# z13 and p3 in four tile positions, an x load order, six group sums on GpSimd, and filler multiplies

### What does this kernel compute?

```python
x = x + _L0_conv_ref(_gn(x), fc_w, fc_b)      # 4x4 windows, gathered, times a 16x16 matrix, restored
x = x + _L1_conv_ref(_gn(x), z2, z3, ...)

def _L1_conv_ref(z1, z2, z3, ...):
    a  = _ln(jnp.transpose(z1, (0, 2, 3, 1)), ln1_w, ln1_b)
    b_ = _ln(jnp.transpose(z2, (0, 2, 3, 1)), ln2_w, ln2_b)
    c  = _ln(jnp.transpose(z3, (0, 2, 3, 1)), ln3_w, ln3_b)
    z12 = _lin(a, l1_w, l1_b) * jax.nn.sigmoid(_lin(a, g1_w, g1_b))
    z13 = _lin(a, l2_w, l2_b) * jax.nn.sigmoid(_lin(a, g2_w, g2_b))
    p2 = _lin(b_, l3_w, l3_b) * jax.nn.sigmoid(_lin(b_, g3_w, g3_b))
    p3 = _lin(c, l4_w, l4_b) * jax.nn.sigmoid(_lin(c, g4_w, g4_b))
    t1 = jnp.einsum('bikc,bkjc->bijc', p2, z12)
    t2 = jnp.einsum('bikc,bjkc->bjic', p3, z13)
    z = t1 + t2
    z = jax.nn.sigmoid(_lin(a, g5_w, g5_b)) * _lin(_ln(z, ln5_w, ln5_b), l5_w, l5_b)
    return jnp.transpose(jax.nn.elu(z), (0, 3, 1, 2))
```

### Which lines change?

x loads 5 and 6 are issued before the fourth z2 load and no longer behind it. The units of z13 and p3 are turned as eight 64-row transposes into two banks, copied to one of three buffers, and projected by 16 matmuls of 64 x 64 stationary elements at four positions of the array; ScalarE copies the next unit before the sigmoid. In triangle 2 GpSimd sums groups 8 to 13 in a buffer of its own (five additions) and VectorE joins that to its sum; 13 multiplies of the identity by itself go into a bank that nobody reads. The first scaling of z reads the reciprocal directly, the last output addition is VectorE's, and the last two steps are stored one by one.

```diff
@@ -91,7 +91,7 @@
 QPX = QJ * C
-STORE_STEPS = 2
+STORES = [*((k, 2) for k in range(0, STEPS - 2, 2)), (STEPS - 2, 1), (STEPS - 1, 1)]
 SCALE_FIRST = 11
@@ -264,6 +264,7 @@
         u_p, u_v, u_e, u_r, u_low, u_o = (sem(f"update_{w}") for w in ("product", "gated", "exp", "relu", "lower", "out"))
+        u_last, pool_sum = sem("update_last_out"), sem("sum_added_by_pool")
         chain_s = sem("dve_chain")
@@ -274,7 +275,7 @@
-        P_AMONG_X = [0, 1, 5]
+        P_AMONG_X = [0, 1, 7]
@@ -355,6 +356,14 @@
+        def by_halves(unit):
+            return set_of(unit) in (Z13, P3)
+        def turned_ap(unit):
+            return g5_out[unit % 3] if by_halves(unit) else aT[unit % 2]
         def p2_out(unit):
@@ -377,6 +386,8 @@
         LATE_GROUPS = 3
+        POOL_SUMS = range(8, NTRI - 2)
+        pool_total = aT[1]
@@ -458,11 +469,14 @@
                     sp.dma_start(up_g[q], sg5_d[:, q * QPX:(q + 1) * QPX]).then_inc(up_gl[q], 16)
-                for k in range(0, STEPS, STORE_STEPS):
-                    sp.wait_ge(u_o, k + STORE_STEPS)
-                    part = up_o[k // QSTEPS][:, k % QSTEPS * BANK:(k % QSTEPS + STORE_STEPS) * BANK]
-                    sp.dma_start(out[:, k * BANK:(k + STORE_STEPS) * BANK], part).then_inc(o_st, 16)
-                sp.wait_ge(o_st, 16 * STEPS // STORE_STEPS)
+                for k, n in STORES:
+                    if k == STEPS - 1:
+                        sp.wait_ge(u_last, 1)
+                    else:
+                        sp.wait_ge(u_o, k + n)
+                    part = up_o[k // QSTEPS][:, k % QSTEPS * BANK:(k % QSTEPS + n) * BANK]
+                    sp.dma_start(out[:, k * BANK:(k + n) * BANK], part).then_inc(o_st, 16)
+                sp.wait_ge(o_st, 16 * len(STORES))
@@ -510,6 +524,14 @@
                     less_first(g)
+                grouped = [[TRI_GROUP, HALF], [1, TRI_GROUP]]
+                for g in POOL_SUMS[1:]:
+                    pool.wait_ge(z_2, g + 1)
+                    before = group_ap(g - 1)
+                    if g > POOL_SUMS[1]:
+                        pool.wait_ge(pool_sum, g - POOL_SUMS[1])
+                        before = view(pool_total, 0, grouped)
+                    pool.tensor_tensor(view(pool_total, 0, grouped), before, group_ap(g), ALU.add).then_inc(pool_sum, 1)
@@ -524,6 +546,8 @@
+                    if k == STEPS - 1:
+                        continue
                     part = slice(k % QSTEPS * BANK, (k % QSTEPS + 1) * BANK)
@@ -532,6 +556,11 @@
             def _(pe):
+                def keep_clock(n, b):
+                    for _ in range(n):
+                        pe.matmul(bank[b], ident, view(ident, 0, [[0, UNIT], [1, P]]), start=True, stop=True)
                 def group_mean(x, o, n):
@@ -546,10 +575,21 @@
                     scaled(pe, unit)
-                    wait(pe, evac, unit - 1)
                     x = unit_ap(unit, [[1, UNIT * TILE]])
+                    if not by_halves(unit):
+                        wait(pe, evac, unit - 1)
+                        for t in range(UNIT):
+                            ins = pe.transpose(bank[unit % 2][:, t * P:(t + 1) * P], x[:, t * TILE:(t + 1) * TILE], ident)
+                        ins.then_inc(turned, 1)
+                        return
+                    wait(pe, evac, unit)
                     for t in range(UNIT):
-                        ins = pe.transpose(bank[unit % 2][:, t * P:(t + 1) * P], x[:, t * TILE:(t + 1) * TILE], ident)
+                        for px in range(2):
+                            half_px = slice(px * C, (px + 1) * C)
+                            o = bank[px][:, t * C:(t + 1) * C]
+                            if set_of(unit) == Z13:
+                                o = view(bank[px], t * COLS, [[P, 2], [1, COLS]])
+                            ins = pe.transpose(o, x[half_px, t * TILE:(t + 1) * TILE], ident[half_px, half_px])
                     ins.then_inc(turned, 1)
@@ -559,12 +599,13 @@
                     wait(pe, lin_r if unit < UNITS_SET // 2 else gated, free)
+                    parts = ((0, slice(0, C)), (1, slice(C, P)), (0, slice(C, P)), (1, slice(0, C)))
                     for t in range(UNIT):
-                        for h in range(2):
+                        for h, px in parts if by_halves(unit) else ((0, slice(0, P)), (1, slice(0, P))):
                             half_rows = slice(h * C, (h + 1) * C)
-                            x = aT[unit % 2][half_rows, t * P:(t + 1) * P]
+                            x = turned_ap(unit)[half_rows, t * P + px.start:t * P + px.stop]
                             w = view(W_OF[s][half_rows, :], h * C, [[TILE, 2], [1, C]])
-                            o = ps[:, at + h * BANK + t * P:at + h * BANK + (t + 1) * P]
+                            o = ps[px, at + h * BANK + t * P:at + h * BANK + (t + 1) * P]
                             ins = pe.matmul(o, x, w, start=True, stop=True)
@@ -672,6 +713,12 @@
                 triangle(B, channel_major, A, channel_major, z_2)
+                pe.wait_ge(z_2, NTRI)
+                keep_clock(4, small_bank)
+                pe.wait_ge(sq_r, NTRI)
+                keep_clock(5, small_bank)
+                pe.wait_ge(u_var, 1)
+                keep_clock(4, small_bank)
@@ -709,16 +756,20 @@
                         src = view(bank[unit % 2], 0, [[1, COLS], [P, UNIT], [COLS, M]])
+                    elif s == P2:
+                        dst, src = aT[unit % 2], bank[unit % 2]
+                        if unit >= 2:
+                            act.wait_ge(proj, unit - 1)
                     else:
-                        dst, src = aT[unit % 2], bank[unit % 2]
+                        dst = view(turned_ap(unit), 0, [[P, UNIT], [C, 2], [1, C]])
+                        src = view(ps, 0, [[C, UNIT], [BANK, 2], [1, C]])
                         if s == Z13:
-                            dst = view(dst, 0, [[COLS, UNIT], [P, M], [1, COLS]])
-                            src = view(src, 0, [[P, UNIT], [COLS, M], [1, COLS]])
-                        if unit % UNITS_SET >= 2 or s == P3:
-                            act.wait_ge(proj, slots_of(unit - 2) + 1)
-                        elif s == Z13:
-                            act.wait_ge(g5_st[unit % 2], 16 * g5_stores(unit % 2))
+                            dst, src = turned_ap(unit), view(ps, 0, [[BANK, 2], [1, 2 * P]])
+                        if s == Z13 and unit % UNITS_SET < 3:
+                            act.wait_ge(g5_st[unit % 3], 16 * g5_stores(unit % 3))
+                        else:
+                            act.wait_ge(proj, slots_of(unit - 3) + 1)
                     act.activation(dst, src, ACT.Copy).then_inc(evac, 1)
@@ -832,9 +883,9 @@
                 for u in range(Z13 * UNITS_SET, 4 * UNITS_SET):
-                    sigmoid(slots_of(u))
                     if u + 2 < 4 * UNITS_SET:
                         copy_turned(u + 2)
+                    sigmoid(slots_of(u))
@@ -993,7 +1044,7 @@
                         p_stats(P_AMONG_X.index(k) + 1)
-                        norm_after[k if k < 2 else k + 2] = P_AMONG_X.index(k) + 1
+                        norm_after[k] = P_AMONG_X.index(k) + 1
                     for j in range(4 * k, 4 * k + 4):
@@ -1124,7 +1175,7 @@
                     dve.wait_ge(*((z_less, g + 1) if g < LATE_GROUPS else (z_2, g + 1)))
-                    wait(dve, sum_r, g)
+                    wait(dve, sum_r, DVE_SUMS.index(g))
                     total = view(sum_z, 0, [[TRI_GROUP, HALF], [1, TRI_GROUP]])
@@ -1132,12 +1183,24 @@
                     dve.tensor_tensor(squares, squares, z_square[g % 3], ALU.add).then_inc(sq_r, 1)
+                DVE_SUMS = [g for g in range(NTRI) if g not in POOL_SUMS]
+                closer = POOL_SUMS.start + 2
+                def squares_after(g):
+                    if g < closer:
+                        return range(max(g - 3, 0), max(g - 2, 0))
+                    return range(2 * g - closer - 3, 2 * g - closer - 1) if g < closer + 2 else range(g - 1, min(g, NTRI - 2))
...
                 for g in range(NTRI):
+                    if g == NTRI - 1:
+                        add_sum(NTRI - 2)
+                        add_squares(NTRI - 2)
                     dve.wait_ge(tri, NTRI + g + 1)
@@ -1146,16 +1209,16 @@
                         dve.tensor_scalar(z_first, z_first, 1.0 / TRI_GROUP, None, ALU.mult).then_inc(first_r, 1)
-                    if g >= 2:
+                    if 2 <= g < POOL_SUMS.start + 2:
                         add_sum(g - 2)
-                    if g >= 3:
-                        add_squares(g - 3)
-                add_sum(NTRI - 2)
-                add_squares(NTRI - 3)
+                    for k in squares_after(g):
+                        add_squares(k)
                 add_sum(NTRI - 1)
-                add_squares(NTRI - 2)
+                dve.wait_ge(sum_r, len(DVE_SUMS))
+                dve.wait_ge(pool_sum, len(POOL_SUMS) - 1)
```

(15 more changed lines are left out.)

### Where does the old version spend its time?

One profiled execution on the slowest core, in us unless ns is written; L12 is line 12 of the kernel. 1 busy time (PEld: TensorE's weight loads), 2 busy tenths in 40 slices (PEclk: granted clock), 3 DMA queues, 4 the chain that ended last, 5 costly groups with the idle time before them and its releaser, 6 DMA issues.

```text
span 485.1 us, 9664 instructions; the slowest of 8 cores (476.8 to 485.1 us)
## 1 busy us (share of the span) xinstructions
PE 407.3 (84%) x3472; PEld 318.1 (66%) x3472; DVE 383.6 (79%) x949; ACT 276.8 (57%) x574; POOL 272.8 (56%) x239
## 2 busy tenths in 40 slices
PE   0786474897999699899998899999999998990993
PEld 0365363432334588677787898888888887990992
DVE  2988888686999864777779892799999975799695
ACT  1056553264676656677876354666666664334694
POOL 0699493050426428999900390487777840940397
PEclk9999987698999669999999999999999999996798
DMA  8969994099998709456857810544455506607834
GB/s 224 335 234 280 332 338 181 0 249 324 295 320 286 243 21 334 150 173 236 284 192 222 259 64 0 175 151 140 151 172 174 176 1 110 153 1 188 245 147 201
DMA packets 48598, 94.12 MB, mean 194 GB/s; under 512 B 18724, under 2 KB 35494, under 8 KB 40872
## 3 DMA queue, kind: packets, MB, share of 16 engines
q1 hardware_dynamic: 27304, 72.54, 46.9%
q10 hardware_dynamic: 21248, 20.97, 13.6%
HBM read 68.34 MB, written 25.17 MB: 193 GB/s over the span
## 4 chain that ended last, share of the span: by engine, by line
PE 55%; DVE 13%; POOL 10%; DMA 8%; ACT 6%; issue 4%; ACTq 1%; SPq 1%; POOLq 0%; DVEq 0%
PE ps L568 18%; PE ps L552 13%; PE ps L583 8%; PE ps L593 7%; DMA arena<-x 7%; DVE arena L884 6%; PE ps L640 5%; POOL arena L503 3%; POOL arena L482 2%; POOL arena L531 2%; POOL arena L479 2%; ACT arena L794 2%; DMA arena<-matrices 2%; ACT arena L791 1%; PE ps L696 1%
## 5 line engine op out<-in xcount | busy, mean ns | idle before, releaser
L479 POOL TENSOR_TENSOR arena<-arena 128x512 f32<-128x512 f32 x126 | 151.9, 1223 | 158.1 <-DVE arena L902 82.1
L568 PE MATMUL ps<-arena 64*128 64x128 f32 x1536 | 116.2, 293 | 1.1 <-ACT arena L722 1.1
L568 PEld LDWEIGHTS ps<-arena 64*128 64x128 f32 x1536 | 97.7, 195 | 18.0 <-issue 16.2
L552 PE MATMUL ps<-arena 128*128 128x128 f32 x512 | 86.7, 295 | 19.9 <-ACT arena L722 12.8
L730 ACT ACTIVATE arena<-ps 128x512 f32<-128x512 f32 x96 | 57.4, 598 | 65.2 <-PE ps L568 50.6
L552 PEld LDWEIGHTS ps<-arena 128*128 128x128 f32 x512 | 57.0, 147 | 39.5 <-issue 26.9
L950 DVE TENSOR_TENSOR arena<-ps,arena 128x512 f32<-128x512 f32 x80 | 54.9, 687 | 34.6 <-ACT arena L730 34.0
L722 ACT ACTIVATE arena<-ps 128x512 f32<-128x512 f32 x128 | 75.8, 594 | 2.4 <-PE ps L552 2.2
L935 DVE TENSOR_TENSOR arena<-arena 128x512 f32<-128x512 f32 x73 | 76.1, 1053 | 0.1
L640 PE MATMUL ps<-arena 128*128 128x512 f32 x128 | 63.6, 646 | 5.7 <-ACT arena L794 5.7
L482 POOL TENSOR_TENSOR arena<-arena 128x512 f32<-128x512 f32 x55 | 59.6, 1084 | 4.3
(11 more groups left out here) (116 smaller groups left out, 403.8 us busy)
## 6 DMA issues: line engine op xcount, KB each, us to landing
arena<-z SPq DMA_DIRECT2D x24, 1024.0 KB, 6.6
arena<-x SPq DMA_DIRECT2D x16, 1024.0 KB, 21.0
x_cols<-arena ACTq DMA_DIRECT2D x16, 512.0 KB, 4.1
x_rows<-arena ACTq DMA_DIRECT2D x16, 512.0 KB, 6.0
arena<-x_cols SPq DMA_DIRECT2D x8, 1024.0 KB, 5.1
arena<-x_rows SPq DMA_DIRECT2D x8, 1024.0 KB, 5.8
sg_d<-arena ACTq DMA_DIRECT2D x16, 256.0 KB, 5.2
arena<-x_cols SPq DMA_DIRECT2D x16, 256.0 KB, 6.9
```

What stands on the lines that cost most here:

```text
L479: pool.tensor_tensor(x, x, factor_ap(unit, shift_p, shift_3, shift_x), ALU.add).then_inc(shifted, 1)
L552: ins = pe.transpose(bank[unit % 2][:, t * P:(t + 1) * P], x[:, t * TILE:(t + 1) * TILE], ident)
L568: ins = pe.matmul(o, x, w, start=True, stop=True)
```

### How long did it take before?

| | before |
|---|---|
| median of 3 runs | 487.74 us (486.47 to 488.54) |
| profiled execution | 486.85 us, span of the core shown 485.1 us |
| busy: TensorE, VectorE, ScalarE, GpSimd | 84%, 79%, 57%, 56% |
| chain that ended last | PE 55%, DVE 13%, POOL 10%, DMA 8%, ACT 6% |
| mean of a scaling (L935), 310 to 400 us | 1.006 us |
| mean of a product (L950), 310 to 400 us | 0.685 us |
| starts around one scaling | L950 352.17, L935 352.77, L950 353.62 |
| two mix products (L640, 128x512), 4 records | 1.97 us |
| GB/s in slices 1 to 6 of 40 (12.1 us each) | 224, 335, 234, 280, 332, 338 |
| granted clock, 437 to 449 us and 449 to 466 us | 0.66, 0.84 |
| last additions of GpSimd (L531) | x5 in 6.21 us from 475.80 |

### What did the forecast say?

TensorE was taken to set the pace in the stage of z13 and p3, with VectorE the next bound. Gains of 6 us there, 3 at the start and 3 at the tail summed to 12 us, giving 476 us, range 466 to 486.

### Faster or slower?

The kernel now needs 1.6% less time.

The changed kernel takes 479.4 us in the median of four runs (478.36 to 480.42), against 487.11 us for the kernel before on the same chip: ratio 0.9835, interval 0.9813 to 0.9858, so about 8 us faster. The profiled execution of the changed kernel spans 478.3 us on its slowest core.

What follows compares the result with a forecast made beforehand.

Steps and rivals of the forecast that it cites:

- z13 and p3: Their stage of 64 units: 1.68 us per unit falls to 1.58, with VectorE the next bound at 1.5; gain 6 us.
- the tail: After triangle 2: first turns and products at full clock, about 2 us, and GpSimd's last addition moved to VectorE; 3 us.
- the x order: Load queue at the start: one slice at 234 GB/s against some 330, about 3.5 us of transfer lost; 3 us back.
- The slower side: Projection: 32 small records at 0.06 to 0.07 us each, 64 us more, ending near 545 us; chance of slower 0.10.

### Why was the prediction right in its total and wrong in three of its terms?

The forecast was 476 us, 12 us less than before, with a range of 466 to 486. Measured were 479.4 us and 8 us less. The direction and the range held; each of the three terms was off. The 8 us come from two places: a load queue that no longer runs empty at the start, and a shorter stage of z13 and p3 (two of the four inputs of the two large products, the triangles). Most of what the second could have brought went in pauses of TensorE, which waited for its own instructions behind the chunk loads. That the total came near is in part luck, as the start brought more than forecast, and the tail nothing.

On the slowest core the first mix product came 6.3 us earlier, of which 4.8 were left at the end of triangle 1. The stage of z13 and p3 brought 2.6 there and the tail lost 0.7, which is the 6.8 us between the two profiled executions (485.1 and 478.3). Undone one at a time, the x order and the new z13 and p3 cost about 5.5 and 4.9 us by the ratios.

**The x order at the start: 3 us forecast, about 5.5 measured.** The mechanism was right. The load queue ran empty behind a z2 load that waits for a free slot; two more x loads ahead of it keep the engines at 331 to 343 GB/s. With only this order put back the kernel took 485.55 us against 488.08 before, a ratio of 0.9948 where the whole change has 0.9835. The term was too small because only the lost transfer was counted. VectorE's last wait for x ended 3.0 us earlier on the slowest core (71.85 for 74.86 us). It then had one chunk of statistics left and not two (2.47 us for 4.96). TensorE's group means behind that, up to the first mix product, took 6.6 us for 7.4, as the first five ran in part at the higher clock (0.36 to 0.39 us each for 0.56 to 0.60). So the first mix product came 6.3 us earlier on that core, and 5.1 us earlier on the latest core of each.

**z13 and p3: 6 us forecast, about 5 measured, by another mechanism.** The stage turns and projects 64 units on TensorE. The forecast expected it to go from 1.68 us a unit to 1.58, where VectorE would be the bound. That step failed. Between pauses the units ran at 1.42 us, VectorE keeping pace. What took the gain was a cost that the forecast didn't have: TensorE ran out of instructions. A unit has 40 multiply records and as many weight loads, where it had 20 of each. The packets of the instruction queue come every 5.3 us instead of every 9.9, and beside the 1 MB chunk loads some come late. TensorE then stops in the middle of a projection, for 0.6 to 3.1 us at a time and 7 us on the slowest core in all, and after the longest stop it ran 8 us at a granted clock of 0.57. The packets' times show it directly. Of 46 stops of over 0.25 us on the eight cores, each ended 1.2 to 1.6 us after an instruction packet, and in 35 cases that packet had started in the last 0.5 us of a chunk's transfer. Two runs show the same by their times. With the projection back at 16 records and the turns kept as changed, the stage, which had taken 102.9 to 106.1 us on the eight cores, took 92.9 to 94.2, and the kernel took 471.03 us (ratio 0.9629). With all 32 records kept but the chunk loads made small, it took 93.3 to 95.0 us and TensorE had no pause of over 0.4 us. So neither the number of instructions nor the loads alone stop it, but both together. With turns and projection put back as they were, the kernel took 484.9 us (ratio 0.9936).

The Trainium skill, page "Runtime: NRT & Kernel Launch", section "Instruction fetch mechanics", says that instructions come in 16 KiB blocks of 256 through a DMA queue of the engine's own and that crossing a block is mostly hidden. The traces agree on the size (16,384 bytes a packet, and ten packets more for 2,612 instructions more). They agree on "mostly hidden" for the kernel before, with a block every 9.9 us, and not here, where they cost 7 us in a stage of 106.

The forecast put the projection at 1.0 us a unit, and it took 1.03. All of the useful part was in the turns, 0.39 us for 0.59. Four positions instead of two brought 0.06 us a unit. The Trainium skill, page "TensorEngine Tiling (Array Packing)", section "Instruction Overhead", gives each matmul about 60 cycles of overhead and warns against taking a tiling factor from a dimension that is already small. No run here shows that overhead by itself. What the traces show is the outcome: the narrow records came every 32 ns where the wide ones came every 68 ns, so twice as many of them took all but the same time. By their shapes, four blocks of 64x64 hold no more elements than two of 64x128.

**The tail: 3 us forecast, nothing measured.** From the start of triangle 2 to the end it was 76.1 to 76.6 us before and is 75.4 to 77.1. The fillers are 13 multiplies into a bank that nobody reads, meant to keep TensorE's clock up until the z turns. The forecast saw that they outlast the statistics, and took them to be over 0.75 us after the old start of the z turns. They end 2.0 to 3.7 us after it, counted from the start of triangle 2. The term that was mis-sized is when they end. They start 2.0 us after the last product of triangle 2, not at once, as the first four wait for VectorE's last addition. Their 11.4 us on the six cores whose clock stays up are the 11 to 12 of the forecast. On the two others, the slowest among them, they take 13.1 us; there the clock is at 0.57 for 4 us. The first scaled z was ready 8.4 us after the last product of triangle 2 where it took 11.2 before, a gain of 2.8 us (4 were forecast) that TensorE could not use. From the first z turn to the end 3 us were won, as forecast, and on the slowest core the later turn (3.7 us) took them back. With the 13 multiplies taken out this stage took 72.1 to 73.1 us on all cores. The whole kernel took 478.55 us then, 0.6% better by the ratios, with intervals that touch (0.9729 to 0.9827, and 0.9813 to 0.9858).

**The main cause** of the 8 us is thus the load order at the start (about 5.5 us) and the new turns and projection of z13 and p3 (about 5 us net of the pauses, nearly all of it by the turns in halves); the tail brings nothing. The two add up to more than 8 us, within what their intervals allow.

**The slower side** named in the forecast, 32 small records at 0.06 to 0.07 us each, did not come: they took 0.032 us.

### What carries over to other kernels?

Count the instructions, not only the columns, when a matmul is cut up: here 32 records saved 0.06 us a unit against 16, and cost 10 to 13 us in the stage, core by core, because the program itself comes by DMA and competes with large loads. A gap of an engine between two instructions that have no wait between them is the sign to look at the instruction queue's packets. A filler that keeps the clock up must end before the work it is kept up for: it is a loss where it delays that work by more than the lower clock would cost (here 6.5 us of delay, for 2.3 us between the first z turn and the end, on the slowest core).

### What did the runs show that was not expected?

- Pauses of TensorE for want of instructions, up to 3.1 us, once a packet is needed every 5.3 us beside chunk loads of 1 MB; none of over 0.4 us at one every 4.7 us with the loads made small. A stopped TensorE went on 1.2 to 1.6 us after a packet had come.
- The mean granted clock was 0.57 in the 8 us around and after the longest pause (350 to 358 us), and also in the filler multiplies themselves: 0.57 from 432 to 436 us on the slowest core, after 2 us without a product. On six of the eight cores the same 2 us were followed by fillers at full clock.
- Waits on a semaphore that is already reached are not free, and not all of them reach the chip: of 35 written per unit the trace has 14, and they cost TensorE 0.50 us a unit (1.96 for 1.46), some 36 ns each.
- How late a block may come before TensorE stops was not measured.
